# Layer-norm variances, scales and shifts of four blocks on GpSimd instead of VectorE, in a graph-network kernel

## The chip, the cores and the metric

One core of a Trainium2 chip runs the whole program. The metric is the time on the device in microseconds (us), as the median of several executions. A profile is one more execution, taken by the hardware profiler. TensorE (PE), VectorE (DVE), ScalarE (ACT) and GpSimd (POOL) each work through their own list of instructions in order; SyncE (SP) issues most of the DMAs. Engines meet only at semaphores.

## The reference

The input `x` has 100,000 rows (nodes) of 128 float32 values. 150,000 directed edges (100,000 of them self loops) are given by `src` and `dst`.

```python
h = relu(layernorm(x))                          # mean and variance of each row, eps 1e-5
for l in 1, 2, 3:                               # three SAGE layers, relu after the first two
    mean = segment_sum(h[src], dst) / max(deg, 1)
    h = mean @ Wl[l] + bl[l] + h @ Wr[l]
x = x + h
h = relu(layernorm(x))
for l in 1, 2, 3:                               # three GCN layers, relu after the first two
    agg = segment_sum((h @ W[l])[src] * norm_src, dst)
    h = agg * norm_dst + b[l]
return x + h
```

There are two layer norms: one over the input, and one over the sum behind the third SAGE layer.

## The kernel before, in words

The rows are cut into 196 blocks of 512 nodes. One block fills a tile of 128 partitions x 512 values, four nodes to a partition. Four blocks with consecutive numbers 4t to 4t+3 are a *group*; there are 49 groups. The program makes seven passes over all blocks: the first pass (NORM) with the first layer norm, then SAGE1 to SAGE3, then GCN1 to GCN3. SAGE3 has the second layer norm in it. The change touches NORM and SAGE3 alone.

Each engine's work in a pass is a list of stages `(ahead, function)` that `for_ring` turns into a loop. In step n an engine takes the list from left to right and does each function for block n + ahead. So a list fixes by hand how far ahead of the oldest block each operation runs, and in which order the operations of one step stand. Eight blocks are in flight, so buffers with a number r repeat every eight blocks, and a value per group is kept in two copies q (as `var0`, `var1`).

**The layer norm of a group.** For every block VectorE takes statistics (`bn_stats`, L1192, four instructions for the four nodes of a partition): for each half of a row's values a count, a mean and a squared deviation. Once per group, small operations on tiles of 128 x 16 combine them:

- `differ` (L1204, L1205): difference `dif` and sum `tot` of the halves' means
- `square` (L1211): `var` = dif x 32 x dif, in one instruction with two multiplications
- `add_square` (L1218, twice): adds the squared deviations of both halves to `var`
- on ScalarE, `deviation` (L701): `std` = sqrt(var/128 + eps)
- `invert` (L1226): `scale` = 1/std
- `scale_out` (L1232, in SAGE3 alone): `scale` times `norm_src`
- `find_shift` (L1242): `shift` = tot x -0.5 x scale, in one instruction

ScalarE's `finish` (L712) then writes relu(row x scale + shift) for the four blocks, SyncE stores these results, and the row buffer is free for the load of a block eight further on (L428).

**NORM.** Besides the statistics VectorE builds the 0/1 tiles from which TensorE counts degrees: two of 784 columns for each block (L1056) and one of 512 (L1051), and adds up a small sum from PSUM (L1065). GpSimd does nothing in this pass.

**SAGE3.** For each block GpSimd issues two gathers (L635) of the source rows of the extra edges. TensorE sums them by target with a 0/1 tile from VectorE (L1279) and VectorE adds the two sums to a ring (L1316). TensorE multiplies by the weights, ScalarE scales the product (`prod_out`, L693), VectorE adds the second product (`combine`, L1173), and the rows of `x` are added (the residual): for even blocks on VectorE (L1184), for odd ones on GpSimd (`odd_residual`, L644). VectorE's statistics of an odd block wait for GpSimd's addition. The order of the stages before, in one step:

```python
# VectorE, SAGE3
stages = [(7, load_starts), (6, fold_margin), (7, add_first), (1, l_differ), (9, onehots), (1, l_square), (7, add_second),
          (1, l_add(0)), (3, l_combine), (1, l_add(1)), (0, l_invert), (2, l_residual), (0, l_scale), (2, l_statistics),
          (0, l_shift)]
# ScalarE, SAGE3
stages = [(4, l_deviation), (14, rows_out_t), (15, stage_idx), (7, l_prod_out), (0, l_finish)]
# GpSimd, SAGE3
for_ring(pool, [(0, odd_residual), (8, gather)] if ph == SAGE3 else [(0, gather)])
```

## Time and profile before

| | |
|---|---|
| median of 3 runs | 4519.63 us (4506.67 to 4522.5) |
| time of the profiled execution | 4523.99 us |
| its span | 4522.1 us |
| mean granted TensorE clock | 0.937 of full speed |
| PE, DVE, ACT, POOL busy | 85%, 86%, 74%, 58% of the span |
| NORM, first statistics to last 0/1 tile of VectorE | 250.7 to 716.0 us |
| SAGE3, first to last addition of GpSimd (L644) | 2046.6 to 2836.4 us |

The busy shares are means over seven unlike passes. What a change to NORM or SAGE3 is worth has to be read from these two stretches.

### The profile page before, as it was taken

To read this page: it belongs to the slowest core of one execution; us is meant where nothing else is said; L and a number is where in the kernel's file an instruction comes from. 1 tells how busy PE (TensorE), PEld (TensorE's weight loads), DVE (VectorE), ACT (ScalarE), POOL (GpSimd) and SP (SyncE) were. 2 spreads that over 40 slices of the span, in tenths; PEclk is the share of its full clock that TensorE was granted. 3 is DMA by queue.
4 is the path that set the end of the run, shared out by engine and by line. 5 is a ranking of instruction groups with operands and counts; after the bars stand their busy time and mean duration, and the time that the engine had idled before them with its cause. 6 is when DMAs were issued, how large, how long until landed. Compare 5 with 4: busy or idle time off the path is not lost.

```text
span 4522.1 us, 133429 instructions
## 1 busy us (share of the span) xinstructions
PE 3844.9 (85%) x25907; PEld 3135.2 (69%) x25907; DVE 3872.1 (86%) x10321; ACT 3357.3 (74%) x9803; POOL 2625.3 (58%) x2478
## 2 busy tenths in 40 slices
PE   0056667999998999999999999699998999888888
PEld 0011115999998999987777777577777777777776
DVE  7999998888887888888889999588886888699998
ACT  0046667999997999977889888677776777666666
POOL 2000003666665666657667776577777777677776
PEclk9975557999999999999999999899999999999999
DMA  2046666666665666658989898788877888799998
GB/s 67 0 156 219 219 220 192 205 204 205 204 195 182 206 205 205 206 180 258 286 272 293 285 289 281 222 252 250 250 236 231 250 251 248 224 311 320 323 320 289
DMA packets 594775, 1041.48 MB, mean 230 GB/s; under 512 B 127956, under 2 KB 129684, under 8 KB 594699
## 3 DMA queue, kind: packets, MB, share of 16 engines
q1 hardware_dynamic: 518283, 883.84, 58.2%
q0 software_dynamic: 76416, 156.83, 15.1%
q8 instruction: 24, 0.39, 0.0%
q14 instruction: 52, 0.43, 0.0%
HBM read 628.11 MB, written 412.67 MB: 230 GB/s over the span
## 4 chain that ended last, share of the span: by engine, by line
PE 34%; DVE 24%; issue 18%; DMA 8%; DVEq 7%; POOL 5%; ACT 3%; SPq 1%; ACTq 1%; POOLq 0%
PE bank L1567 11%; PE bank L1574 7%; POOL slot_rows L635 4%; DMA slot_rows<-h_b,idx_four 4%; DVE bn L1192 4%; PE bank L1599 4%; DMA slot_rows<-h_a,idx_four 3%; DVE ring L1316 3%; PE bank L1581 3%; PE bank L1582 3%; DVE xt_sb L1056 2%; DVEq L1291 2%; DVE part L1173 2%; DVE onehot L1279 2%; PE bank L1570 2%
## 5 line engine op out<-in xcount | busy, mean ns | idle before, releaser
L635 POOL DMA_INDIRECT slot_rows<-h_a,idx_four x1176 | 1205.7, 1025 | 1167.8 <-issue 1136.7
L635 POOL DMA_INDIRECT slot_rows<-h_b,idx_four x1176 | 1235.4, 1051 | 534.0 <-issue 490.2
L1316 DVE TENSOR_TENSOR ring<-ring,bank 128x368 f32 x2352 | 1254.6, 533 | 273.0 <-PE bank L1582 158.9
L1279 DVE TENSOR_SCALAR onehot<-cst,slot_place 128x368 fp32r<-128x368 f32 x2352 | 900.3, 424 | 0.3 <-DVE wb L1130 0.2
L1599 PE MATMUL bank<-cst,x_rows 128*128 128x128 f32 x4704 | 721.9, 278 | 74.6 <-DMA x_rows<-h_b 52.5
L693 ACT ACTIVATE part<-bank,inv_deg 128x128 f32<-128x128 f32 x2352 | 678.3, 379 | 125.6 <-PE bank L1574 116.3
L754 ACT COPY ring<-bank 128x512 f32<-128x512 f32 x1176 | 717.2, 610 | 35.8 <-PE bank L1599 35.8
L1581 PE MATMUL bank<-onehot,slot_hi 128*128 128x368 f32 x1960 | 732.8, 374 | 10.4 <-issue 5.6
L1567 PEld LDWEIGHTS bank<-w_l,ring 128*128 128x128 f32 x4704 | 594.3, 192 | 137.1 <-issue 74.5
L1567 PE MATMUL bank<-w_g,ring 128*128 128x128 f32 x4704 | 684.2, 289 | 0.0
L1567 PE MATMUL bank<-w_l,ring 128*128 128x128 f32 x4704 | 637.2, 279 | 44.5 <-DVE ring L1328 36.9
L761 ACT CAST slot_hi<-slot_rows 128x256 fp32r<-128x256 f32 x980 | 418.5, 427 | 338.1 <-DMA slot_rows<-h_b,idx_four 182.7
L1567 PEld LDWEIGHTS bank<-w_g,ring 128*128 128x128 f32 x4704 | 571.7, 192 | 135.6 <-issue 135.6
L1582 PE MATMUL bank<-onehot,slot_lo 128*128 128x368 f32 x1960 | 647.2, 330 | 0.0
L1574 PEld LDWEIGHTS bank<-w_r,xt_sb 128*128 128x128 f32 x4704 | 622.8, 193 | 23.8
L1599 PEld LDWEIGHTS bank<-cst,x_rows 128*128 128x128 f32 x4704 | 566.6, 144 | 82.8 <-DMA x_rows<-h_b 56.7
L1574 PE MATMUL bank<-w_r,xt_sb 128*128 128x128 f32 x4704 | 623.4, 275 | 0.0
L1286 DVE TENSOR_TENSOR slot_lo<-slot_rows,slot_hi 128x256 fp32r<-128x256 f32 x980 | 411.4, 420 | 246.1 <-ACT slot_hi L761 215.4
L723 ACT ACTIVATE result<-bank,norm_both 128x128 f32<-128x128 f32 x1568 | 446.3, 367 | 16.9 <-PE bank L1567 16.6
L1173 DVE TENSOR_TENSOR part<-part,bank 128x512 f32<-128x512 f32 x588 | 398.4, 678 | 13.1 <-ACT part L693 13.0
L1581 PEld LDWEIGHTS bank<-onehot,slot_hi 128*128 128x128 f32 x1960 | 373.2, 190 | 14.3 <-issue 13.4
L1582 PEld LDWEIGHTS bank<-onehot,slot_lo 128*128 128x128 f32 x1960 | 375.1, 191 | 0.0
(176 smaller groups left out, 4615.7 us busy)
## 6 DMA issues: line engine op xcount, KB each, us to landing
h_a<-result SPq DMA_DIRECT2D x588, 256.0 KB
x_rows<-h_a SPq DMA_DIRECT2D x588, 256.0 KB
h_b<-result SPq DMA_DIRECT2D x588, 256.0 KB
x_rows<-h_b SPq DMA_DIRECT2D x588, 256.0 KB
res_rows<-x SPq DMA_DIRECT2D x198, 256.0 KB
res_rows<-residual SPq DMA_DIRECT2D x196, 256.0 KB
out<-result SPq DMA_DIRECT2D x195, 256.0 KB
keys<-x SPq DMA_DIRECT2D x192, 256.0 KB, 3.4
```

The lines of the kernel that those rows point to most:

```text
L635: pool.indirect_dma_start(slot_rows[k][:, j, :], None, H_IN[ph][:, :], bass.IndirectOffsetOnAxis(ap=idx_four[r // UN][:, k * PAIR + j:k * ...
L693: last_op = act.activation(part[k][:, at], prod[k % 2][:, at], ACT.Copy, scale=factor[:, bass.ds(b * RPP + i, 1)])
L723: last_op = act.activation(result[k][:, at], prod[k % 2][:, at], ACT.Relu, scale=norm_both[:, bass.ds(b * RPP + i, 1)])
L754: act.copy(ring[:, :, r * P:(r + 1) * P], x_t[k % 2][:, :].rearrange("d (i p) -> d i p", i=RPP))\
L1173: dve.tensor_tensor(part[k][:, :], part[k][:, :], prod_x[k % 2][:, :], ALU.add).then_inc(s["combined"], 1)
L1279: last_op = dve.tensor_scalar(onehot[k][:, j, :], place_iota, slot_place[:, bass.ds(b * PAIR + j, 1)], None, ALU.is_equal)
L1316: return dve.tensor_tensor(at, at, slot_banks(ph, k)[j][:, 0:WIN].rearrange("d (i p) -> d i p", i=RPP), ALU.add)
L1567: last_op = pe.matmul(prod[k % 2][:, at], sums[i], w[:, :], start=ph in SAGES, stop=True, skip_group_check=ph in GCNS)
L1574: last_op = pe.matmul(prod_x[k % 2][:, at], x_cols[:, at], w_r[l][:, :], start=False, stop=True, skip_group_check=True)
L1581: pe.matmul(banks[j][:, 0:WIN], slot_hi[k][:, j, :], onehot[k][:, j, :], start=True, stop=False)
L1582: return pe.matmul(banks[j][:, 0:WIN], slot_lo[k][:, j, :], onehot[k][:, j, :], start=False, stop=True)
L1599: last_op = pe.transpose(x_t[k % 2][:, at], x_rows[k][:, at], ident)
```

## The change

GpSimd takes over `differ`, `square`, `add_square`, `scale_out` and `find_shift`, in both passes. VectorE keeps the statistics and the reciprocal, ScalarE the square root. `square` and `find_shift`, one instruction with two multiplications each before, become two instructions each, the second by a tile that holds a constant (`quarter`, `minus_half`). That makes eight instructions per group in NORM (from six on VectorE) and nine in SAGE3 (from seven). In SAGE3 GpSimd's steps are also moved by two: `odd_residual` and `gather` keep their distance of eight blocks, and the new stages stand around them.

```diff
+        quarter, minus_half = sb("quarter", [P, UN * RPP]), sb("minus_half", [P, UN * RPP])
...
+            def differ(ph, t, r):
+                if r % UN == UN - 1:
+                    q = r // UN
+                    mean_a, mean_b, _, _ = halves(q)
+                    pool.wait_ge(s_moments, nth([NORM, SAGE3], ph, t, UN - 1))
+                    pool.tensor_tensor(dif[q][:, :], mean_a, mean_b, ALU.subtract).then_inc(s_dif, 1)
+                    pool.tensor_tensor(tot[q][:, :], mean_a, mean_b, ALU.add).then_inc(s_dif, 1)
...
+                    pool.wait_ge(s_dif, group_done(ph, t) * 2)
+                    pool.tensor_tensor(var[q][:, :], dif[q][:, :], dif[q][:, :], ALU.mult).then_inc(s_square, 1)
+                    pool.wait_ge(s_square, group_done(ph, t) * 2 - 1)
+                    pool.tensor_tensor(var[q][:, :], var[q][:, :], quarter[:, :], ALU.mult).then_inc(s_square, 1)
...
+                    pool.wait_ge(ready, group_done(ph, t) * (2 if n == 0 else 1))
+                    pool.tensor_tensor(var[q][:, :], var[q][:, :], halves(q)[2 + n], ALU.add).then_inc(done_now, 1)
...
+                    pool.wait_ge(s_inverse, group_done(ph, t))
+                    pool.tensor_tensor(scale[q][:, :], scale[q][:, :], norm_src[:, bass.ds(t * (UN * RPP), UN * RPP)], ALU.mult)\
+                       .then_inc(s_scaled, 1)
...
+                    pool.tensor_tensor(shift[q][:, :], tot[q][:, :], scale[q][:, :], ALU.mult).then_inc(s_product, 1)
+                    pool.wait_ge(s_product, group_done(ph, t))
+                    pool.tensor_tensor(shift[q][:, :], shift[q][:, :], minus_half[:, :], ALU.mult).then_inc(s_rstd, 1)
...
+                for_ring(pool, [(0, variance), (0, scales)])
...
-                for_ring(pool, [(0, odd_residual), (8, gather)] if ph == SAGE3 else [(0, gather)])
+                for_ring(pool, [(0, scales), (2, odd_residual), (10, gather), (1, variance)] if ph == SAGE3 else [(0, gather)])
...
-                    stages = [(0, n_invert), (1, n_differ), (2, n_statistics), (0, n_shift), (1, n_square), (1, count_tile(0)), (1, n_add(0)),
-                              (0, add_degrees), (1, n_add(1)), (1, count_tile(1))]
+                    stages = [(0, n_invert), (2, n_statistics), (1, count_tile(0)), (0, add_degrees), (1, count_tile(1))]
...
-                    stages = [(7, load_starts), (6, fold_margin), (7, add_first), (1, l_differ), (9, onehots), (1, l_square), (7, add_second),
-                              (1, l_add(0)), (3, l_combine), (1, l_add(1)), (0, l_invert), (2, l_residual), (0, l_scale), (2, l_statistics),
-                              (0, l_shift)]
+                    stages = [(7, load_starts), (6, fold_margin), (7, add_first), (9, onehots), (7, add_second),
+                              (3, l_combine), (0, l_invert), (2, l_residual), (2, l_statistics)]
```

The instructions as they stand on VectorE in NORM, around the reciprocal of a group, before (ISA and REGISTER_ALU rows are waits and address sums; L1056 and L1065 build and add counts):

```order
L1218 TENSOR_TENSOR var1<-var1,bn61 128x16
L1063 REGISTER_ALU
L1065 ISA
L1065 TENSOR_TENSOR deg_wide<-deg_wide,bank4 128x24
L1218 TENSOR_TENSOR var1<-var1,bn61 128x16
L1056 ISA
L1056 TENSOR_SCALAR xt_sb3<-iota16,wa 128x784
L1225 ISA
L1226 RECIPROCAL scale1<-std1 128x16
L1192 BN_STATS bn60<-res_rows1 128x6 x4
L1242 SCALAR_TENSOR_TENSOR shift1<-tot1,scale1 128x16
```

And on VectorE at the same place after the change:

```order
L1141 REGISTER_ALU
L1143 ISA
L1143 TENSOR_TENSOR deg_wide<-deg_wide,bank4 128x24
L1134 ISA
L1134 TENSOR_SCALAR xt_sb3<-iota16,wa 128x784
L1276 REGISTER_ALU
L1278 ISA
L1279 RECIPROCAL scale1<-std1 128x16
L1270 BN_STATS bn60<-res_rows1 128x6 x4
```

The two additions and the shift have left VectorE's list; the reciprocal still stands two steps behind the last statistics of its group.

On VectorE in SAGE3, from `combine` to the statistics of an odd block (here `res_rows1`), before:

```order
L1173 TENSOR_TENSOR part2<-part2,bank6 128x512
L1225 ISA
L1226 RECIPROCAL scale1<-std1 128x16
L1232 ISA
L1232 TENSOR_TENSOR scale1<-scale1,norm_src 128x16
L1192 BN_STATS bn60<-res_rows1 128x6 x4
L1242 SCALAR_TENSOR_TENSOR shift1<-tot1,scale1 128x16
```

The same place on VectorE after the change:

```order
L1251 TENSOR_TENSOR part2<-part2,bank6 128x512
L1276 REGISTER_ALU
L1278 ISA
L1279 RECIPROCAL scale1<-std1 128x16
L1270 BN_STATS bn60<-res_rows1 128x6 x4
```

The reciprocal still stands ahead of the statistics of the odd block, whose rows GpSimd has to finish first.

On GpSimd in SAGE3, around the addition to an odd block's rows (`keys`, `part1`), before (DMA rows are gathers):

```order
L632 ISA
L635 DMA slot_rows0<-h_a,idx_four1 128x128 x2
L642 ISA
L643 ISA
L644 TENSOR_TENSOR keys<-keys,part1 128x512
L632 REGISTER_ALU
L635 DMA slot_rows1<-h_a,idx_four1 128x128 x2
```

The same place on GpSimd after the change (the two gathers into `slot_rows0` and the first four operations of the variance stand just ahead of it):

```order
L645 TENSOR_TENSOR var0<-var0,bn60 128x16 x2
L651 ISA
L651 TENSOR_TENSOR scale0<-scale0,norm_src 128x16
L658 REGISTER_ALU
L661 TENSOR_TENSOR shift0<-tot0,scale0 128x16
L663 TENSOR_TENSOR shift0<-shift0,minus_half 128x16
L708 ISA
L709 ISA
L710 TENSOR_TENSOR keys<-keys,part1 128x512
L698 REGISTER_ALU
L701 DMA slot_rows1<-h_a,idx_four1 128x128 x2
```

The whole variance, and behind it scale and shift with their wait for the reciprocal (L651 ISA), now stand between the gathers of one block and the addition for the odd block, with the following gathers behind that.

## Rows read from the trace of the kernel before

**Rows 1.** Stretches: length; busy PE, PEld, DVE, ACT, POOL; PEclk; DMA share; GB/s

```profile
300.00:700.00 400.00, 257.55 (x1014) 74.93 (x1013) 392.68 (x1643) 276.26 (x715) 0.00 (x0) 0.52 0.68 221
2150.00:2800.00 650.00, 609.82 (x3943) 493.15 (x3942) 584.29 (x1855) 577.66 (x1661) 453.37 (x396) 0.99 0.91 287
```

**Rows 2.** Timeline of NORM: start us, us, engine, line [idle before, releaser]

```profile
500.02 0.25 DVE L1226 RECIPROCAL scale<-std 128x16 f32<-128x16 f32 x1 [0.22 <-ACT std L701]
...
501.16 6.26 ACT L712 ACTIVATE result<-keys,shift,scale 128x128 f32<-128x128 f32 x16 [1.39 <-DVE shift L1242]
...
502.34 0.86 DVE L1192 BATCH_NORM_STATS2 bn<-res_rows 128x6 f32<-128x128 f32 x4
...
503.12 0.67 DVE L1051 TENSOR_TENSOR xt_sb<-place_pq,iota 128x512 f16<-128x512 f16 x1
...
504.47 0.86 DVE L1192 BATCH_NORM_STATS2 bn<-res_rows 128x6 f32<-128x128 f32 x4
...
509.02 0.31 ACT L701 ACTIVATE std<-var,eps 128x16 f32<-128x16 f32 x1 [1.59 <-DVE var L1218]
...
509.47 0.25 DVE L1226 RECIPROCAL scale<-std 128x16 f32<-128x16 f32 x1
```

**Rows 3.** DMA issues in 300 to 700 us: KB each, median us to landing

```profile
keys<-x SPq DMA_DIRECT2D x84, 256.0 KB, 3.4
```

**Rows 4.** Groups in 2150 to 2800 us: count, busy us, mean ns, idle before

```profile
L635 POOL DMA_INDIRECT slot_rows<-h_a,idx_four x317 | 326.0, 1028 | 84.5 <-issue 77.4
```

**Rows 5.** Timeline of VectorE in SAGE3

```profile
2426.30 0.18 DVE L1204 TENSOR_TENSOR dif<-bn 128x16 f32<-128x16 f32 x1
2426.39 0.18 DVE L1205 TENSOR_TENSOR tot<-bn 128x16 f32<-128x16 f32 x1
...
2428.50 0.17 DVE L1218 TENSOR_TENSOR var<-var,bn 128x16 f32<-128x16 f32 x1
...
2431.73 0.68 DVE L1173 TENSOR_TENSOR part<-part,bank 128x512 f32<-128x512 f32 x1
2432.33 0.24 DVE L1226 RECIPROCAL scale<-std 128x16 f32<-128x16 f32 x1
...
2432.81 0.86 DVE L1192 BATCH_NORM_STATS2 bn<-keys 128x6 f32<-128x128 f32 x4
```

**Rows 6.** Timeline of GpSimd in SAGE3

```profile
2413.23 1.58 POOL L644 TENSOR_TENSOR res_rows<-res_rows,part 128x512 f32<-128x512 f32 x1 [0.93 <-DVE part L1173]
2414.96 1.01 POOL L635 DMA_INDIRECT slot_rows<-h_a,idx_four  x1 [0.15 <-issue]
...
2418.88 0.99 POOL L635 DMA_INDIRECT slot_rows<-h_a,idx_four  x1 [0.31 <-issue]
2421.47 1.64 POOL L644 TENSOR_TENSOR res_rows<-res_rows,part 128x512 f32<-128x512 f32 x1 [1.59 <-DVE part L1173]
```

**Rows 7.** Timeline of ScalarE in SAGE3

```profile
2428.71 0.31 ACT L701 ACTIVATE std<-var,eps 128x16 f32<-128x16 f32 x1 [1.09 <-DVE var L1218]
...
2429.87 1.16 ACT L693 ACTIVATE part<-bank,inv_deg 128x128 f32<-128x128 f32 x4
```

**Rows 8.** Timeline of VectorE and GpSimd in SAGE3, where both want SBUF

```profile
2411.03 0.72 DVE L1279 TENSOR_SCALAR onehot<-cst,slot_place 128x368 fp32r<-128x368 f32 x2
...
2415.22 0.90 DVE L1279 TENSOR_SCALAR onehot<-cst,slot_place 128x368 fp32r<-128x368 f32 x2
...
2421.31 0.68 DVE L1184 TENSOR_TENSOR res_rows<-res_rows,part 128x512 f32<-128x512 f32 x1
...
2460.87 1.27 POOL L644 TENSOR_TENSOR keys<-keys,part 128x512 f32<-128x512 f32 x1 [1.00 <-DMA keys<-x]
```

**Rows 9.** Timeline of GpSimd at the start of the program

```profile
0.26 0.10 POOL L1706 MEMSET const-float32-0.0<- 128x1 f32 x1 [0.26 <-issue]
```

**Rows 10.** TensorE behind a wait in SAGE3: timeline, and the stretch after it

```profile
2266.11 1.56 PE L1567 MATMUL bank<-w_l,ring 128*128 128x128 f32 x8 [1.57 <-DVE ring L1328]
...
2266.50:2269.90 3.40, 3.40 (x18) 3.25 (x18) 3.06 (x8) 1.76 (x5) 1.13 (x2) 0.53 0.89 251
```

More of the change, by code:

```diff
@@ new lines, in group_variance, with group_scales, moments_phase, variance @@
+            def group_variance(ph, t, r):
+                differ(ph, t, r)
+                square(ph, t, r)
+                add_square(ph, t, r, 0)
+                add_square(ph, t, r, 1)
+            def group_scales(ph, t, r):
+                if ph == SAGE3:
+                    scale_out(ph, t, r)
+                find_shift(ph, t, r)
+            def moments_phase(ph):
+                def variance(t, k, r, b, u):
+                    group_variance(ph, t, r)
+                def scales(t, k, r, b, u):
+                    group_scales(ph, t, r)
+                for_ring(pool, [(0, variance), (0, scales)])
@@ L644, in odd_residual, with variance, scales @@
                     pool.tensor_tensor(row_bufs[r], row_bufs[r], part[k][:, :], ALU.add).then_inc(s_res[1], 1)
-                for_ring(pool, [(0, odd_residual), (8, gather)] if ph == SAGE3 else [(0, gather)])
+                def variance(t, k, r, b, u):
+                    group_variance(ph, t, r)
+                def scales(t, k, r, b, u):
+                    group_scales(ph, t, r)
+                for_ring(pool, [(0, scales), (2, odd_residual), (10, gather), (1, variance)] if ph == SAGE3 else [(0, gather)])
             def fast():
+                moments_phase(NORM)
                 for ph in LAYERS:
@@ L652, in general @@
             def general():
+                moments_phase(NORM)
                 for ph in LAYERS:
@@ L671, in general @@
                                                 bounds_check=N - 1, oob_is_err=False).then_inc(s_scat[n], 16)
+                    if ph == SAGE3:
+                        moments_phase(ph)
             if_slots(pool, fast, general)
@@ L859, in begin @@
                 start(dve.memset(eps[:, :], EPS))
+                start(dve.memset(quarter[:, :], D / 4.0))
+                start(dve.memset(minus_half[:, :], -0.5))
                 dve.memset(wb[:, 0:CHW].bitcast(I32), OOB).then_inc(s_clear, 1)
@@ L1193, in statistics @@
                 last_op.then_inc(s_moments, 1)
-            def halves(q):
-                return [bn6[q][:, :, n] for n in (1, 4, 2, 5)]
-            def differ(ph, t, r):
-                if r % UN == UN - 1:
-                    q = r // UN
-                    mean_a, mean_b, _, _ = halves(q)
-                    dve.wait_ge(s_moments, nth([NORM, SAGE3], ph, t, UN - 1))
-                    dve.tensor_tensor(dif[q][:, :], mean_a, mean_b, ALU.subtract).then_inc(s_dif, 1)
-                    dve.tensor_tensor(tot[q][:, :], mean_a, mean_b, ALU.add).then_inc(s_dif, 1)
-            def square(ph, t, r):
-                if r % UN == UN - 1:
-                    q = r // UN
-                    dve.wait_ge(s_dif, group_done(ph, t) * 2)
-                    dve.scalar_tensor_tensor(var[q][:, :], dif[q][:, :], D / 4.0, dif[q][:, :], ALU.mult, ALU.mult).then_inc(s_square, 1)
-            def add_square(ph, t, r, n):
-                if r % UN == UN - 1:
-                    q = r // UN
-                    ready, done_now = ((s_square, s_part_var), (s_part_var, s_var))[n]
-                    dve.wait_ge(ready, group_done(ph, t))
-                    dve.tensor_tensor(var[q][:, :], var[q][:, :], halves(q)[2 + n], ALU.add).then_inc(done_now, 1)
             def invert(ph, t, r):
@@ L1226, in invert @@
                     dve.reciprocal(scale[q][:, :], std[q][:, :]).then_inc(s_inverse, 1)
-            def scale_out(ph, t, r):
-                if r % UN == UN - 1:
-                    q = r // UN
-                    dve.wait_ge(s_inverse, group_done(ph, t))
-                    dve.tensor_tensor(scale[q][:, :], scale[q][:, :], norm_src[:, bass.ds(t * (UN * RPP), UN * RPP)], ALU.mult)\
-                       .then_inc(s_scaled, 1)
-            def find_shift(ph, t, r):
-                if r % UN == UN - 1:
-                    q = r // UN
-                    if ph == SAGE3:
-                        dve.wait_ge(s_scaled, group_done(ph, t) - TURNS)
-                    else:
-                        dve.wait_ge(s_inverse, group_done(ph, t))
-                    dve.scalar_tensor_tensor(shift[q][:, :], tot[q][:, :], -0.5, scale[q][:, :], ALU.mult, ALU.mult).then_inc(s_rstd, 1)
             def norm_phase(counting):
```

61 lines of the change are left out of this document (23 added, 38 removed).

## The prediction

> **What bounds the kernel now.** The busy shares of the whole page mix seven passes, so I first cut out a stretch of each pass that the change touches. In NORM VectorE is busy for 392.7 of 400 us, ScalarE for 276 and TensorE for 258 at about half clock: VectorE is the bound [rows 1]. In SAGE3 TensorE is busy for 610 of 650 us, VectorE for 584, ScalarE for 578, and the DMA engines for 0.91 of the time; GpSimd, at 453, looks like the one with room [rows 1]. That look is what the change rests on, and what has to be tested against the order of the waits.
>
> The second view is the timeline. In NORM a group begins with a reciprocal at 500.02 and the next with one at 509.47, a period of 9.45 us; a block without small operations lasts from 502.34 to 504.47, 2.13 us [rows 2]. In SAGE3 317 gathers in 650 us, eight to a group, make 39.6 groups and a period of 16.4 us [rows 4]. There GpSimd idles in one way only that counts: ahead of its addition for an odd block, 0.93 and 1.59 us, until VectorE has combined the block [rows 6].
>
> **The change in NORM.** Four plain blocks are 8.52 us and the reciprocal holds VectorE for 0.17 more before the statistics behind it can start, together 8.69. So the six small operations and their effects are worth 9.45 - 8.69 = 0.76 us per group, not the sum of their durations: they overlap their neighbours, as `dif` and `tot` do, which start 0.09 us apart at 0.18 us each [rows 5]. Over 48 groups in steady flow (of 49) that is -36 us.
>
> Two things take from it. First the chain: from the end of a group's last statistics (504.47 + 0.86 = 505.33) to its reciprocal (509.47 before, about 3.4 us after the change, since two blocks less the statistics lie between) six operations of GpSimd and the root must fit. ScalarE needs 0.45 us from the start of the root to the reciprocal [rows 2], so GpSimd has about 2.9 us, or 0.48 us for each operation.
>
> What one small operation costs on GpSimd, call it p (duration plus the wait for the one before, on whose result it rests), no row shows. The nearest rows: a memset of 128 x 1 takes 0.10 us [rows 9], the addition of 128 x 512 takes 1.27 us when nothing is in its way [rows 8], and the same kind of operation on VectorE takes 0.18 [rows 5]. On the line through the first two, 16 columns take 0.10 + 1.17 x 16/512 = 0.14 us. With the 0.15 us that GpSimd leaves between its addition and the gather behind it [rows 6] that is 0.29; I take p = 0.30. The lower end is 0.14 (nothing between), the upper end 0.45 (twice VectorE's duration of 0.18, and a gap of 0.09). The addition's 1.27 us would be another end above, but nearly all of it is columns.
>
> Second, the two engines get in each other's way. GpSimd's addition takes 1.64 us when it starts at 2421.47 while VectorE's addition with two SBUF inputs runs until 2421.99 [rows 6, 8]: 0.37 more than the 1.27 of one that is met by VectorE's addition for its first 0.05 us alone. In the other direction VectorE's pair of 0/1 tiles takes 0.90 us rather than 0.72 beside a gather [rows 6, 8]. In NORM VectorE has such an operation under way for about 1.3 of each 2.13 us (the tile of 512 columns with two inputs, 0.67, and two of 784) [rows 2]. If an operation of GpSimd waits for the one under way to end, some of the six wait 0.1 to 0.6 us, and the 2.9 us are just used up; if half of the eight operations each hold up VectorE by 0.1 us, 0.4 us come back. I keep 0.3 of the 0.76 us: 48 x 0.3 = **-15 us**. The bounds are -36 (no contact) and, if GpSimd's chain takes 4.4 us rather than 2.9, a stall of 1.5 us per group against 0.76 saved, +0.74 x 48 = +35.
>
> The Trainium skill ("SBUF — State Buffer", section "SBUF: two separate sides") states that VectorE in a two-port mode or with two SBUF inputs and GpSimd share one port pair as an exclusive lock for a whole instruction. The trace agrees with the 1.64 and 1.27 us. With a proportional sharing instead the sum in NORM would be the whole -36 us; with the lock and a full block for every operation, +35.
>
> The row buffers have to be back in time too: `finish` of a group's first block begins 1.14 us after the reciprocal and takes 6.26/4 = 1.57 us, and the load lands 3.4 us after its issue [rows 2, 3]. That leaves a few tenths in a period of 8.7 us and is no bound at 9.15.
>
> **The change in SAGE3.** VectorE loses 0.09 to 0.10 us for each of `dif`, `tot`, `square`, the two additions and the shift, and between reciprocal and statistics 0.48 - 0.17 = 0.31 us [rows 5]: together 0.87 us per group, -42 us over 48 groups if VectorE alone set the pace. It will not. Read GpSimd's new list from one reciprocal to the next. `scale_out` waits for the reciprocal. Behind it stand two more small operations, then the addition for an odd block, then the gathers of two blocks, the other odd block's addition, the gathers of two more blocks, then the six operations of the next variance. ScalarE's root waits for that variance, and ScalarE's `prod_out` stands behind the root in the same step. VectorE's `combine` waits for `prod_out`, and the next reciprocal stands behind `combine`. That is a closed loop through four queues. Its length:
>
> - reciprocal 0.24 [rows 5] and handover 0.1: 0.34
> - three dependent operations on GpSimd, 3p: 0.90
> - the first addition, VectorE waiting for it and so not in its way: 1.27 [rows 8]
> - four gathers: 2418.88 + 0.99 - 2414.96 = 4.91, and 0.15 ahead of them [rows 6]: 5.06
> - the second addition, sometimes met by VectorE, between 1.27 and 1.64: 1.45
> - four gathers: 5.06
> - the variance, 6p: 1.80, and handover 0.1
> - from the variance's end at 2428.67 to the end of `prod_out` at 2431.03, root and two copies of ScalarE between them [rows 5, 7]: 2.36
> - `combine` to the reciprocal, 2431.73 to 2432.33: 0.60 [rows 5]
>
> The sum is 18.94 us with p = 0.30, or 16.24 + 9p. Before, the loop was open: GpSimd did not wait for the reciprocal, and the variance was VectorE's. Against 16.4 us the loop costs 2.54 us per group, 48 x 2.54 = **+122 us**. With p = 0.14 it is 17.5 and +53; with p = 0.45, 20.3 and +187.
>
> Inside the loop VectorE is seen to wait at two places: at the statistics of the odd block behind each reciprocal, for 3p and the addition, over 2 us, and at `combine`. TensorE's work of 610/39.6 = 15.4 us per group and ScalarE's 14.6 [rows 1] fit into 18.9.
>
> TensorE will however wait for over 1.5 us once per group. Behind a wait of 1.57 us its granted clock was 0.53, near the lower of its levels (1.2 of 2.4 GHz), for 3.4 us, where eight weight products took 1.56 us [rows 10]. Such a stretch costs at most 3.4/2 = 1.7 us of TensorE's work, and 15.4 + 1.7 = 17.1 is still below 18.9: hidden by the wait itself. If the low clock lasts twice as long, that is 18.8, and it begins to add.
>
> Two memsets at the start are some tenths. The sum: 4524.0 (the profiled execution) + 122 - 15 = 4631; the median of the runs lies 4.4 us below that execution, so 4627.
>
> **Rivals.**
>
> *Faster: GpSimd has room, the loop does not close.* It speaks for this that GpSimd is busy for 0.70 of SAGE3 only and VectorE for 0.90 [rows 1]. Then SAGE3 gives -42 and NORM -36: 4442. VectorE sets the pace again where 16.24 + 9p falls under 16.4 - 0.87 = 15.5, which no p above zero does; the whole is no slower from 16.4 + 15/48 = 16.7 downward, p = 0.05. So some link of the loop would have to be shorter than its row. Chance 0.05.
>
> *One wait, not a loop.* VectorE waits at the odd block's statistics alone: 0.34 + 0.90 + 1.27 = 2.5 us from reciprocal to statistics in place of 0.48, less 0.56 saved elsewhere, +1.46 x 48 = +70, and NORM -15: 4575. Against it: GpSimd's own work in a group is by then 2.7 + 2.7 + 10.1 = 15.5 us, and it must still wait for the reciprocal. Chance 0.12.
>
> *TensorE's clock joins in.* Each wait is followed by two or three times as long at 1.2 GHz, TensorE becomes part of the loop, about 20.5 us per group: +197 - 15, 4702. Chance 0.10.
>
> *NORM gives nothing or loses.* The moved work comes back through the shared port: 0 to +35 there, so 4642 to 4677 in all. The Trainium skill ("Perfetto Trace Analysis", section "Optimizing Scalar/DVE Operations") warns that moving work between VectorE and GpSimd may not help for that reason. Chance 0.25, inside the forecast's range or just above.
>
> **How the numbers follow.** The loop forecast with p from 0.2 to 0.4 gives SAGE3 +78 to +165 and NORM -36 to +20: 4560 to 4705, chance 0.73 with NORM's rival mostly inside. The single wait (4575) and the clock (4702) also lie in it; what is left out is the faster case, p over 0.4, and a clock that stays low. I give 4555 to 4715. A measurement of this kernel tells apart about 0.5%, 23 us. Slower by more than that: all cases but the first, and a loop with p near its lower end and NORM at its best (+53 - 36 = +17, chance 0.03): 0.92. Within it 0.03, faster 0.05.
>
> **What would show it.** In SAGE3: a period near 18.9 us; statistics of odd blocks that idle for about 2 us with GpSimd's addition as releaser, and `combine` idle behind ScalarE's `part`; ScalarE idle ahead of the root with GpSimd as releaser; GpSimd busy almost without a gap but for the wait for the reciprocal. In NORM: a period between 8.7 and 9.5 us, and VectorE's operations with two inputs longer than 0.67 where GpSimd's fall on them. Wrong would be: small operations of GpSimd far from 0.3 us, each 0.1 us being worth 43 us; a low clock through SAGE3; a reciprocal in NORM that waits for over a microsecond.

## The result and the profile after

The changed kernel takes 4630.67 us (median of 4 runs, 4629.04 to 4636.01), the kernel before 4521.07 us on the same chip: a ratio of 1.0247 [1.0228, 1.0267], slower. The forecast was 4627. That agreement is luck: it hides three misses that cancel, +37 us in SAGE3, -27 in NORM and -12 outside both, for which the forecast had no term. I read them from the starts of VectorE's reciprocals, one per group, in both traces:

| stretch of the trace | before, us | after, us | difference | forecast |
|---|---|---|---|---|
| NORM, 48 full groups | 455.6 (9.49 each) | 413.8 (8.62 each) | -41.8 | -15 |
| SAGE3, first reciprocal to last | 774.5 (16.33 each) | 933.9 (19.69 each) | +159.4 | +122 |
| everything else | 3292.0 | 3279.7 | -12.3 | 0 |
| span | 4522.1 | 4627.4 | +105.3 | +107 |

(The periods of SAGE3 are means over its 47 full groups; one short group follows. Of the -12.3 us 1 lies ahead of NORM's first reciprocal, 5 between the two stretches, and 6 behind SAGE3's last; why these shrank no run shows.)

The ratios here and below leave out two executions that took far longer than the others of their kernels: one of four of e1 (8339 us) and one of six of e11 (5817 us).

From the page of after, its span, and each engine's busy time, share and instructions over the whole program, in which no engine stands at its limit:

```profile
span 4627.4 us, 133912 instructions
...
PE 3898.1 (84%) x25907; PEld 3180.5 (69%) x25907; DVE 3802.0 (82%) x9686; ACT 3354.7 (72%) x9803; POOL 2834.7 (61%) x3311
```

The stretches of [rows 1] in the changed kernel (same columns), and one behind a wait of TensorE:

```profile
300.00:700.00 400.00, 271.17 (x1098) 86.90 (x1098) 388.84 (x1457) 302.17 (x778) 136.67 (x363) 0.55 0.73 239
2150.00:2800.00 650.00, 552.89 (x3291) 443.47 (x3291) 466.04 (x1313) 482.41 (x1386) 422.71 (x624) 0.93 0.77 238
...
2417.25:2420.65 3.40, 3.40 (x15) 3.25 (x16) 3.08 (x7) 0.82 (x3) 2.78 (x3) 0.50 0.88 196
```

In NORM VectorE is as full as before, but with more blocks in the 400 us: it is still the bound. In SAGE3 all engines and the DMA queues have room, VectorE 466 of 650 us against 584 before. No engine is the bound; that leaves a chain through several of them, which the experiments test. GpSimd, which got the work, is busy for less of the stretch than before (423 us against 453), since each group takes longer; per group its work rose from 11.4 to 12.8 us.

**NORM.** Timeline of the changed kernel, GpSimd and VectorE at the end of one group (as [rows 2]):

```profile
502.68 0.23 DVE L1279 RECIPROCAL scale<-std 128x16 f32<-128x16 f32 x1
...
507.83 0.66 DVE L1129 TENSOR_TENSOR xt_sb<-place_pq,iota 128x512 f16<-128x512 f16 x1
507.98 0.61 POOL L629 TENSOR_TENSOR dif<-bn 128x16 f32<-128x16 f32 x1 [4.47 <-DVE bn L1270]
508.42 0.41 DVE L1134 TENSOR_SCALAR xt_sb<-iota,wa 128x784 f16<-128x784 f16 x1
508.56 0.37 POOL L630 TENSOR_TENSOR tot<-bn 128x16 f32<-128x16 f32 x1
...
509.71 1.00 POOL L645 TENSOR_TENSOR var<-var,bn 128x16 f32<-128x16 f32 x2
...
511.31 0.23 DVE L1279 RECIPROCAL scale<-std 128x16 f32<-128x16 f32 x1
```

The group takes 8.63 us, which is four blocks and nothing for the moved operations. GpSimd's six need 510.71 - 507.98 = 2.73 us: a difference that takes 0.22 us when nothing is in its way takes 0.61 here, ending as VectorE's tile of 512 columns ends. It then gets in although VectorE's next tile is already under way. VectorE does not pay for that. The group of its 512-column tiles over the whole trace (busy us, mean ns), after:

```profile
L1129 DVE TENSOR_TENSOR xt_sb<-place_pq,iota 128x512 f16<-128x512 f16 x196 | 129.8, 662 | 0.0
```

Before they took 677 ns on average, and the tiles of 784 columns went from 417 to 406: these operations are, if anything, shorter now.

**SAGE3.** Timeline of the changed kernel over one round of the loop and the start of the next (as [rows 5 to 7]), all engines that take part:

```profile
2394.23 0.22 POOL L651 TENSOR_TENSOR scale<-scale,norm_src 128x16 f32<-128x16 f32 x1 [4.08 <-DVE scale L1279]
...
2395.01 1.27 POOL L710 TENSOR_TENSOR res_rows<-res_rows,part 128x512 f32<-128x512 f32 x1
...
2401.44 1.28 POOL L710 TENSOR_TENSOR res_rows<-res_rows,part 128x512 f32<-128x512 f32 x1
...
2407.98 0.26 POOL L629 TENSOR_TENSOR dif<-bn 128x16 f32<-128x16 f32 x1
...
2409.10 0.53 POOL L645 TENSOR_TENSOR var<-var,bn 128x16 f32<-128x16 f32 x2
2409.67 0.31 ACT L777 ACTIVATE std<-var,eps 128x16 f32<-128x16 f32 x1 [4.56 <-POOL var L645]
...
2410.35 0.59 ACT L830 COPY ring<-bank 128x512 f32<-128x512 f32 x1
2410.82 1.15 ACT L769 ACTIVATE part<-bank,inv_deg 128x128 f32<-128x128 f32 x4
2411.14 0.54 DVE L1338 TENSOR_TENSOR ring<-ring,bank 128x368 f32 x1 [2.12 <-ACT ring L830]
...
2412.69 0.68 DVE L1251 TENSOR_TENSOR part<-part,bank 128x512 f32<-128x512 f32 x1
2413.29 0.24 DVE L1279 RECIPROCAL scale<-std 128x16 f32<-128x16 f32 x1
2413.71 0.22 POOL L651 TENSOR_TENSOR scale<-scale,norm_src 128x16 f32<-128x16 f32 x1 [4.08 <-DVE scale L1279]
2414.01 0.22 POOL L661 TENSOR_TENSOR shift<-tot,scale 128x16 f32<-128x16 f32 x1
...
2414.51 1.26 POOL L710 TENSOR_TENSOR keys<-keys,part 128x512 f32<-128x512 f32 x1
2415.80 0.87 DVE L1270 BATCH_NORM_STATS2 bn<-keys 128x6 f32<-128x128 f32 x4 [2.28 <-POOL keys L710]
2415.92 1.03 POOL L701 DMA_INDIRECT slot_rows<-h_a,idx_four  x1
...
2417.25 2.07 PE L1554 MATMUL bank<-w_l,ring 128*128 128x128 f32 x8 [3.54 <-DVE ring L1350]
```

GpSimd idles 4.08 us ahead of the scale. ScalarE idles 4.56 us ahead of the root, then copies the ring; VectorE waits 2.12 us for that copy and runs the end of the block up to the reciprocal; and 2.28 us more for the odd block's rows. TensorE waits 3.54 us for VectorE's fold of the ring (L1350), which stands behind those statistics once in two groups; the eight products behind it take 2.07 us instead of 1.05, at a granted clock of 0.50, which is 1.2 of 2.4 GHz. The chain of waits of the changed kernel from 2150 to 2800 us (who waits, for whom: us in total, times, longest):

```profile
POOL scale L651 <- DVE scale L1279: 139.1, 33, 5.3
ACT std L777 <- POOL var L645: 93.8, 33, 4.7
...
PE bank L1554 <- DVE ring L1350: 56.6, 16, 3.5
DVE ring L1338 <- ACT ring L830: 56.5, 42, 2.1
DVE bn L1270 <- POOL res_rows L710: 38.5, 17, 2.3
DVE bn L1270 <- POOL keys L710: 36.4, 16, 2.3
```

There are 33 groups in the stretch: the first two rows are in every one, TensorE's wait is in every second, and the odd block's wait (17 + 16) in every one.

### The profile page after: what moved, and what is told of

It is laid out like the page before. It is cut to its first block, busy times and chain, and to the rows that moved or that the text cites. A ratio compares the mean times of both kernels' runs of the same rounds, so it can differ in the third digit from the quotient of the medians.

```text
span 4627.4 us, 133912 instructions
## 1 busy us (share of the span) xinstructions
PE 3898.1 (84%) x25907; PEld 3180.5 (69%) x25907; DVE 3802.0 (82%) x9686; ACT 3354.7 (72%) x9803; POOL 2834.7 (61%) x3311
## 4 chain that ended last, share of the span: by engine, by line
PE 37%; issue 22%; DVE 13%; POOL 11%; DMA 8%; DVEq 4%; ACT 3%; POOLq 1%; SPq 1%; ACTq 1%
PE bank L1554 12%; POOL slot_rows L701 8%; PE bank L1561 8%; PE bank L1586 5%; DMA slot_rows<-h_b,idx_four 4%; PE bank L1568 3%; PE bank L1569 3%; DMA slot_rows<-h_a,idx_four 3%; DVE bn L1270 3%; DVE ring L1338 2%; PE bank L1557 2%; DVE xt_sb L1134 2%; ACT part L769 1%; DVEq L1313 1%; PE bank L1510 1%
## 5 line engine op out<-in xcount | busy, mean ns | idle before, releaser
L1554 PEld LDWEIGHTS bank<-w_l,ring 128*128 128x128 f32 x4704 | 614.0, 197 | 180.1 <-issue 122.3
L1554 PE MATMUL bank<-w_l,ring 128*128 128x128 f32 x4704 | 656.1, 284 | 89.8 <-DVE ring L1350 81.8
L1561 PEld LDWEIGHTS bank<-w_r,xt_sb 128*128 128x128 f32 x4704 | 638.0, 197 | 25.9
L1561 PE MATMUL bank<-w_r,xt_sb 128*128 128x128 f32 x4704 | 637.1, 279 | 0.0
```

What stands on the lines that cost most here:

```text
L1554: last_op = pe.matmul(prod[k % 2][:, at], sums[i], w[:, :], start=ph in SAGES, stop=True, skip_group_check=ph in GCNS)
L1561: last_op = pe.matmul(prod_x[k % 2][:, at], x_cols[:, at], w_r[l][:, :], start=False, stop=True, skip_group_check=True)
```

## The experiments

Ratios are to the kernel before on the same chip, with their 95% interval. Periods are means over full groups in each kernel's profile; "half" is the time between the second reciprocal of SAGE3 and its last but one in which TensorE's granted clock was about half (before: 13.7 us).

| kernel | what differs | ratio | NORM / SAGE3 us per group | half, us |
|---|---|---|---|---|
| before | | 1 | 9.49 / 16.33 | 14 |
| the change | | 1.0247 [1.0228, 1.0267] | 8.62 / 19.69 | 130 |
| e1 | NORM part alone | 0.9912 [0.9882, 0.9942] | 8.62 / 16.47 | 14 |
| e2 | SAGE3 part alone | 1.0344 [1.0322, 1.0366] | 9.44 / 19.57 | 116 |
| e3 | SAGE3's variance alone | 1.0090 [1.0069, 1.0111] | 9.44 / 17.15 | 27 |
| e4 | SAGE3's scale and shift alone | 1.0292 [1.0267, 1.0317] | 9.44 / 19.15 | 130 |
| e5 | three more operations in the loop | 1.0330 [1.0309, 1.0350] | 8.62 / 20.50 | 133 |
| e6 | root behind ScalarE's copies | 1.0137 [1.0116, 1.0158] | 8.62 / 18.77 | 99 |
| e7 | odd addition ahead of the scale | 1.0168 [1.0148, 1.0187] | 8.62 / 18.98 | 17 |
| e8 | variance ahead of one block's gathers | 1.0070 [1.0049, 1.0090] | 8.62 / 18.09 | 55 |
| e9 | e6, e7 and e8 together | 1.0104 [1.0089, 1.0119] | 8.62 / 18.38 | 65 |
| e10 | e9 with the scales on VectorE | 1.0047 [1.0033, 1.0062] | 8.62 / 17.55 | 55 |
| e11 | e1 with e6's order | 0.9940 [0.9925, 0.9956] | 8.62 / 16.88 | 58 |
| e12 | e1, eight more operations in NORM | 0.9908 [0.9887, 0.9930] | 8.63 / 16.56 | 17 |

### The two passes apart, and the two halves of SAGE3's part

For e1 to e4 the change's code stands behind three flags; where one is False, VectorE does that part as before.

```diff
+NORM_ON_POOL, VARIANCE_ON_POOL, SCALES_ON_POOL = True, False, False    # e1
+NORM_ON_POOL, VARIANCE_ON_POOL, SCALES_ON_POOL = False, True, True     # e2
+NORM_ON_POOL, VARIANCE_ON_POOL, SCALES_ON_POOL = False, True, False    # e3
+NORM_ON_POOL, VARIANCE_ON_POOL, SCALES_ON_POOL = False, False, True    # e4
```

> The first pass as in the change, SAGE3 as before. Three theories are told apart by the first runs. Loop: in SAGE3 a chain reciprocal, GpSimd, ScalarE, VectorE closes and sets 19.6 us per group in place of 16.3; in the first pass nothing waits. One wait: the whole cost of SAGE3 is VectorE's wait of 2.3 us for the addition of the odd block behind each reciprocal. Port: GpSimd's small operations hold up VectorE where both want SBUF. Loop and one wait expect the first pass to keep its 42 us (period 8.63 us against 9.51) and SAGE3 to be as before: 4479 us, ratio 0.991. Port expects the same saving only if it is SAGE3's own; the first pass has most contact, so a loss elsewhere would show here as 4500 or more.

> SAGE3 as in the change, the first pass as before. Loop: the two passes are independent, SAGE3 costs what the whole change costs plus the 42 us of the first pass: 4521 + 152 = 4673 us, ratio 1.033 to 1.034, period in SAGE3 19.6 us. If the 42 us were given back later by SAGE3 (rows or buffers in another state), the ratio would be nearer to 1.025.

Both came as expected, and they add up: -0.88% and +3.44% make +2.56%, against 2.47% measured for both. NORM's part alone is faster than before and than the change; SAGE3's part carries the whole loss and more.

> In SAGE3 GpSimd works out the variance alone; scale and shift stay on VectorE, the first pass is as before. Loop: GpSimd no longer waits for a reciprocal, the chain is open, VectorE is rid of five operations at 0.09 to 0.10 us: -0.47 us per group, -23 us, 4498 us (ratio 0.995). One wait: the same. Port: no gain or a loss, 4521 to 4550, since six of the nine small operations are still on GpSimd.

Missed: 1.0090, not 0.995. With the scales on VectorE GpSimd waits for no reciprocal, and I took the loop to be open. It is not. The timeline of e3 in SAGE3, over one round of another loop:

```profile
2405.77 0.54 DVE L1419 TENSOR_TENSOR ring<-ring,bank 128x368 f32 x1 [1.91 <-ACT ring L848]
...
2412.34 0.68 DVE L1269 TENSOR_TENSOR part<-part,bank 128x512 f32<-128x512 f32 x1
...
2413.11 1.65 POOL L728 TENSOR_TENSOR keys<-keys,part 128x512 f32<-128x512 f32 x1 [2.27 <-DVE part L1269]
...
2421.28 0.54 POOL L657 TENSOR_TENSOR var<-var,bn 128x16 f32<-128x16 f32 x2
...
2421.84 0.31 ACT L795 ACTIVATE std<-var,eps 128x16 f32<-128x16 f32 x1 [2.98 <-POOL var L657]
...
2422.52 0.59 ACT L848 COPY ring<-bank 128x512 f32<-128x512 f32 x1
...
2423.33 0.54 DVE L1419 TENSOR_TENSOR ring<-ring,bank 128x368 f32 x1 [2.10 <-ACT ring L848]
```

The variance stands behind four gathers on GpSimd, these behind an odd block's addition, and that waits for VectorE's combine, as before. So the root comes 3 us late, and the ring copy behind it stops VectorE once in each group, for 1.7 us on average and 2.1 at most. That is a second way round, with no reciprocal in it: from VectorE's ring addition to its combine and GpSimd's addition 7.34 us, that addition and four gathers 6.75, the variance 1.98, root and ring copy up to the next such ring addition 1.49, together 17.56 us in the round shown; the mean period is 17.15.

> In SAGE3 GpSimd works out scale and shift alone; the variance stays on VectorE, the first pass is as before. VectorE still waits for scale, shift, shift and the addition of the odd block behind each reciprocal, but the variance does not hang on GpSimd's gathers. Loop: reciprocal to statistics is 2.5 us in place of 0.48, less 0.08 for the shift, at most +1.95 us per group, about 18.3 us, +95 us: 4616 us (1.021). One wait (it is the whole cost of SAGE3 in the change): +150 and the variance's saving lost, 4690 us (1.037).

Between the two: 19.15 us a group. The chain of waits of e4 from 2150 to 2800 us:

```profile
POOL scale L663 <- DVE scale L1297: 189.3, 34, 7.6
ACT part L787 <- PE bank L1676: 87.5, 37, 4.3
...
DVE bn L1288 <- POOL keys L728: 38.7, 17, 2.3
```

GpSimd's three operations behind the reciprocal by themselves do most of the harm: 2.82 us a group, +2.9%, where both halves together do +3.4%. The variance is on VectorE here, so the loop through GpSimd's variance is open; what is left is VectorE's wait of 2.3 us for the odd block's addition, and the waits of TensorE and ScalarE behind it. ScalarE's `prod_out` waits for TensorE, which is at half clock for 130 us. How much of e4 is the clock and how much the wait no run separates. So e4 does not speak for the loop, and taken alone it would fit a single wait with a high price. But e6 and e8 below keep this wait in full (79.5 and 79.6 us in the stretch) and take 18.77 and 18.09 us a group, so 19.15 is not what the wait costs in the change. Why e4 is slower than they are stays open.

### The price of an operation on GpSimd

```diff
                     pool.tensor_tensor(var[q][:, :], var[q][:, :], quarter[:, :], ALU.mult).then_inc(s_square, 1)
+                    if ph == SAGE3:
+                        for m in range(3):
+                            pool.wait_ge(s_square, 2 * pool_groups(ph, t) + extra_before(ph, t) + m)
+                            pool.tensor_tensor(var[q][:, :], var[q][:, :], ones[:, 0:UN * RPP], ALU.mult).then_inc(s_square, 1)
```

> The change, and in SAGE3 three more multiplications by ones in GpSimd's variance, each waiting for the one before (0.30 us each). Loop: the period of SAGE3 grows by all of it, 3 x 0.30 = 0.9 us, 19.6 to 20.5, +43 us: 4674 us, ratio to the kernel before 1.034. One wait, port: GpSimd idles for 4 us ahead of each reciprocal, so 0.9 us more of work ahead of that costs nothing: 4631 us (1.025).

The period rose by 0.81 us, 0.27 for each operation, as a closed loop asks (1.0330 against the 1.034 expected). If VectorE's single wait had set the pace, nothing would have come of it, since these stand in none of its waits. Groups of lines of e5, 2150 to 2800 us:

```profile
L659 POOL TENSOR_TENSOR var<-var,ones 128x16 f32<-128x16 f32 x93 | 25.0, 269 | 7.3
...
L804 ACT ACTIVATE std<-var,eps 128x16 f32<-128x16 f32 x31 | 9.5, 307 | 121.2 <-POOL var L666 121.2
```

ScalarE's idle time ahead of the root is 121.2/31 = 3.9 us, against 93.8/33 = 2.8 in the change.

### Three links of the loop, each shortened

```diff
-                    stages = [(4, l_deviation), (14, rows_out_t), (15, stage_idx), (7, l_prod_out), (0, l_finish)]
+                    stages = [(14, rows_out_t), (15, stage_idx), (4, l_deviation), (7, l_prod_out), (0, l_finish)]   # e6
-                for_ring(pool, [(0, scales), (2, odd_residual), (10, gather), (1, variance)] if ph == SAGE3 else [(0, gather)])
+                for_ring(pool, [(2, odd_residual), (0, scales), (10, gather), (1, variance)] if ph == SAGE3 else [(0, gather)])   # e7
+                for_ring(pool, [(0, scales), (2, odd_residual), (10, gather), (2, variance)] if ph == SAGE3 else [(0, gather)])   # e8
```

> The change, with ScalarE's root behind its two copies of the step instead of ahead of them, in SAGE3. Loop, with the copy into the ring as its link (root, copy, VectorE's first ring addition, tile, second addition, combine, reciprocal: 3.66 us from the variance's end): the copy no longer waits for the variance, what is left is root, prod_out, combine, 2.05 us, so up to -1.6 us per group, -50 to -77 us: 4555 to 4580 us. Loop with prod_out as its link (as predicted, 2.36 + 0.60 us): -1.0 us per group, 4583. One wait: no change, 4631.

It gained 0.92 us a group. That is less than the ring copy as the link allowed for (-1.6) and near what `prod_out` as the link gave (-1.0), so the size does not tell the two apart. The waits do: in the stretch from 2150 to 2800 us VectorE's ring additions wait 12.0 us for the ring copy, where they waited 56.5 in the change, and `combine` waits 2.9 us for `prod_out` in e6 and has no such wait in the change there. So the link between ScalarE and VectorE in the change was the ring copy. Why only 0.92 us came of it stays open.

> The change, with GpSimd's addition for the odd block ahead of scale and shift in its step instead of behind them, in SAGE3. VectorE's wait of 2.3 us behind each reciprocal is gone. Loop: one addition, 1.27 us, leaves the loop: 19.6 to 18.3 us, -61 us: 4570 us (1.011). One wait: all of SAGE3's cost goes, 3.3 us per group: 4475 us.

VectorE's wait at the odd statistics is all but gone (8 us in the stretch against 75), and TensorE's half clock with it (17 us), yet the period falls by 0.71 only. This wait alone cannot have been the bound of the change: that theory falls here. It is also less than the 1.27 us of the addition that left the loop. Groups of the gathers (busy us, mean ns | idle before), the change first, then e7, both from 2150 to 2800 us:

```profile
L701 POOL DMA_INDIRECT slot_rows<-h_a,idx_four x261 | 267.9, 1026 | 71.6 <-issue 60.1 <-PE bank L1570 5.5 <-DVE part L1251 1.5
```

```profile
L719 POOL DMA_INDIRECT slot_rows<-h_a,idx_four x270 | 292.6, 1084 | 86.2 <-issue 85.9 <-PE bank L1685 0.3
```

Eight gathers a group at 58 ns more are 0.46 us, and GpSimd's idle time ahead of them rose by 0.35 us a group; together that is more than the missing 0.56. The gathers are longer for what VectorE does as they start. Of the 366 in e7's full groups 55 start while VectorE adds two SBUF tiles (L1280) and take 1.33 us, 83 start during a 0/1 tile (L1382) and take 1.11, and the rest take 1.00 to 1.03. In the change only 21 start beside such an addition (1.11 us).

> The change, with GpSimd's variance one step earlier, ahead of the gathers of one block, in SAGE3. Loop: the two gathers (2.6 us) move into the time in which GpSimd waits for the reciprocal and leave the loop: 17.0 us, and VectorE with its wait of 2.3 us needs 17.5: -2.1 us per group, -100 us: 4530 us (1.002). One wait: no change, 4631.

1.60 us a group, the largest of the three, and short of the 2.1 forecast and of the 2.6 us that the two gathers passed take. GpSimd's variance now waits itself for VectorE's statistics in every second group or so. The chain of waits of e8, 2150 to 2800 us:

```profile
POOL dif L641 <- DVE bn L1288: 16.8, 16, 2.4
```

### All together, and what was left out

```diff
+                for_ring(pool, [(2, odd_residual), (0, scales), (10, gather), (2, variance)] if ph == SAGE3 else [(0, gather)])   # e9, with e6's order on ScalarE
+                for_ring(pool, [(2, odd_residual), (10, gather), (2, variance)] if ph == SAGE3 else [(0, gather)])   # e10, SCALES_ON_POOL False, e6's order
+                for_ring(pool, [(0, odd_residual), (8, gather)] if ph == SAGE3 else [(0, gather)])   # e11: e1 with e6's order
```

> The change with all three moves in SAGE3: addition of the odd block ahead of scale and shift, variance one step earlier, root behind the copies. Loop: the savings of the three single moves (0.9, 0.7 and 1.6 us of the 19.67 us per group) add up until VectorE's own work, 15.5 us, sets the pace: about 16.5 us, as before the change, and with the first pass's 42 us the whole is 4478 us, ratio 0.990. One wait: 4475 with the first of them already. If the three hide behind one another, 17.5 us per group or more, 4530.

Missed, and by much: the three gains sum to 3.2 us a group and together give 1.31, less than e8 alone. The chain of waits of e9, 2150 to 2800 us, and below it the group of VectorE's 0/1 tiles in that stretch and two lines of the timeline:

```profile
POOL slot_rows L719 <- issue: 104.9, 277, 2.1
...
ACT result L806 <- POOL shift L675: 59.2, 33, 2.6
...
PE bank L1685 <- DMA slot_rows<-h_a,idx_four: 43.1, 19, 2.9
```

```profile
L1382 DVE TENSOR_SCALAR onehot<-cst,slot_place 128x368 fp32r<-128x368 f32 x278 | 171.2, 656 | 0.0
...
2433.12 2.07 DVE L1382 TENSOR_SCALAR onehot<-cst,slot_place 128x368 fp32r<-128x368 f32 x2
...
2433.38 1.27 POOL L728 TENSOR_TENSOR keys<-keys,part 128x512 f32<-128x512 f32 x1
```

Ahead of the gathers GpSimd idles 104.9 us that no releaser explains (60.1 in the change), TensorE waits for gathers that land late, and ScalarE's `finish` for the shift; the last two waits come to 1.3 and 0.8 us in the change.

The last block shows what is new on VectorE. Its 0/1 tiles take 656 ns on average, 426 in the kernel before and in the change: 63 of the 366 in e9's full groups take over 1 us (1.74 on average, where the median is 0.41), and each of these ends 0.22 us behind the end of GpSimd's 128 x 512 addition. The pair shown, 2.07 us instead of 0.73, holds one of them. Most of them begin while a gather is being issued, with the addition close behind it (0.02 to 0.03 us), and VectorE gets in only behind both. In the kernel before there is no such tile and in the change one, as there the addition mostly runs while VectorE waits for it or beside its statistics. In 21 of the 47 groups two tiles are held up, and in most of these VectorE stands idle for less than 2 of the 18.66 us. Over the pass the time held comes to 1.8 us a group, nearly all that lies between the 16.5 expected and the 18.38 measured. That is an upper bound, as some of it falls where VectorE would have waited anyway; no run takes it away by itself. (e7 has 33 such tiles, 1.1 us a group, but there VectorE waits 3.4 us a group for the ring copy in any case.)

> First pass on GpSimd; in SAGE3 the variance on GpSimd one step early, scale and shift on VectorE, root behind the copies. GpSimd never waits for a reciprocal. Loop: nothing closes and the variance is no longer late (that cost 0.8 us per group with the variance alone on GpSimd in its first place), VectorE is rid of 0.47 us per group: 15.9 us, -20 us, and the first pass -42: 4459 us, ratio 0.986. If the variance is still late or the gathers are held up by VectorE, 16.5 us: 4487.

> First pass on GpSimd; SAGE3 all on VectorE as before, with ScalarE's root behind its two copies. VectorE sets the pace of SAGE3, ScalarE's wait for the variance is 1.6 us per group and its copies were nearly always ready: 0 to -0.3 us per group. -42 to -57 us: 4464 to 4479 us, ratio 0.988 to 0.991. It also tells how much of the next kernel's gain would be the root's place alone.

Both missed upward. e11 shows one reason: with an open loop e6's order costs 0.41 us a group (16.88 against 16.47). VectorE's reciprocal does not wait in any full group, so the later root is not in its way. ScalarE's `prod_out` waits for TensorE instead. The chain of waits of e11, 2150 to 2800 us:

```profile
ACT part L787 <- PE bank L1677: 36.9, 26, 2.5
```

In e1 that row is 9.5 us. Half clock occurs in 17 of e11's 47 full groups, which take 18.04 us on average, and in 4 of e1's, which take 17.88; the other groups take 16.22 and 16.34. So the whole loss lies in groups in which TensorE ran at half clock for a while; what made it wait there no run isolates. What helps a closed loop can hurt an open one, and a part of why e9 and e10 fell short may be e6's order. In e10 another part is the held 0/1 tiles: 42 of them, at most 1.2 us a group of the 1.65 between 15.9 and 17.55. How the two share the rest stays open.

### Does GpSimd's work cost VectorE anything in NORM?

```diff
+                    if ph == NORM:
+                        for m in range(8):
+                            pool.wait_ge(s_more, 8 * t + m + 1)
+                            pool.tensor_tensor(more[m % 2][:, :], more[(m + 1) % 2][:, :], quarter[:, :], ALU.mult).then_inc(s_more, 1)
```

> First pass on GpSimd with eight more multiplications of GpSimd per group on tiles of their own, behind the shift (they change no result); SAGE3 as before. Port: each operation of GpSimd that meets a VectorE operation with two inputs or two-port mode holds it up by about 0.05 to 0.1 us, as the prediction had it: +0.4 us per group, period 9.0 us, 4500 us (ratio 0.995). If GpSimd slips in between without holding up VectorE: period 8.63 as without them, 4479 (0.991).

The ratio is that of e1 within the intervals. Stretch 300 to 700 us of e12:

```profile
300.00:700.00 400.00, 274.65 (x1096) 86.94 (x1096) 388.68 (x1456) 301.13 (x776) 254.57 (x715) 0.53 0.73 239
```

GpSimd works 254.6 us instead of 136.7, and VectorE has the same 1456 or 1457 instructions in the same 389 us. Sixteen small operations cost it no more than eight: nothing that can be measured.

## Why the prediction was right in its number and where it was wrong, step by step

**NORM, predicted -15 (bounds -36 to +35), measured -42.** The step that failed is "if half of the eight operations each hold up VectorE by 0.1 us, 0.4 us come back. I keep 0.3 of the 0.76 us". Nothing comes back (e12); the saving is 9.49 - 8.62 = 0.87 us a group. It is even over the bound: I had taken one group of 9.45 for the mean of 9.49, and 8.69 for what remains where 8.62 does. The first half of the contact was right: GpSimd's operations do wait for VectorE's, up to the end of the one under way, and the 2.73 us of their chain fit into the 2.9 worked out; the reciprocal waits in two of 49 groups, the first and the last (1.6 us in all). The rule that I set against the row (the Trainium skill, "SBUF — State Buffer", section "SBUF: two separate sides": whichever starts first holds the pair and the other is fully blocked) agrees with GpSimd's side, 0.61 for 0.22 us. Of a block on VectorE's side these small operations show nothing, 662 against 677 ns; GpSimd's additions of 128 x 512 show it plainly in e7, e9 and e10, where 138 0/1 tiles were held to 0.22 us behind the addition's end. So the rival that NORM gives nothing falls, and with it the warning that the offload might not help: in NORM it does, by 0.9%.

**SAGE3, predicted +2.54 us a group, measured +3.36.** The mechanism, a closed loop through GpSimd, ScalarE and VectorE, is what e5, e6, e7 and e8 show, each of which changes one link and moves the period. The terms, read from the timeline above, from the scale at 2394.23 to the scale at 2413.71:

| link | predicted | measured | from |
|---|---|---|---|
| three operations | 0.90 | 0.78 | 2394.23 to 2395.01 |
| first addition | 1.27 | 1.27 | to 2396.28 |
| gap and four gathers | 5.06 | 5.16 | to 2401.44 |
| second addition | 1.45 | 1.28 | to 2402.72, not lengthened by VectorE |
| gap and four gathers | 5.06 | 5.26 | to 2407.98 |
| variance and handover | 1.90 | 1.69 | to 2409.67 |
| root to reciprocal | 2.96 | 3.62 | to 2413.29 |
| reciprocal and handover | 0.34 | 0.42 | to 2413.71 |
| sum | 18.94 | 19.48 | |

Groups in which TensorE has no long wait take 19.55 us, near that sum. p is right: 2414.01 - 2413.71 = 0.30. Seven links were together put 0.12 too long. The step that failed is "from the variance's end to the end of `prod_out`", then "`combine` to the reciprocal": `combine` does not wait for `prod_out`. ScalarE's ring copy holds up VectorE's first ring addition, and between that and the reciprocal lie a tile, a second ring addition and the combine. That link is 0.66 us longer than I put it, 31 us over 47 groups. My own rows had it: the variance ended at 2428.67 and the reciprocal began at 2432.33, 3.66 us later [rows 5]. By taking `combine` to start where `prod_out` ends I left out the 0.70 us between the two (2431.03 to 2431.73).

The rival of **TensorE's clock** comes in by a little at most. Every second group has the wait of 3.54 us at the fold and half clock behind it, and from 2157 to 2792 us such groups take 20.13 us on average, the others 19.55. Over the pass the mean is 19.69, so this is worth at most 0.14 to 0.29 us a group, 7 to 14 us. It may be less: in the kernel before, every second group, the one with the fold, is longer by 0.75 us too (16.70 against 15.95), and only four of them had half clock. The remaining 0.07 us is the base, 16.33 rather than 16.4.

**One wait, not a loop** (4575) falls by e5 and e7 as what sets the pace of the change. e8 speaks against it too, as it keeps the wait and is 1.60 us a group faster. The price of 1.46 us a group was not shown to be right: e8 loses 1.76 to the kernel before and e4 2.82, each with more half clock than before. **No loop** (4442) falls by the period itself. Of the marks named, GpSimd's addition as releaser of the odd statistics (2.28 us), ScalarE's idle time ahead of the root, and GpSimd's idle time at the scale (4.08 us) were there, and the period came at 19.7, not 18.9; `combine` waiting for `part` was not there. In NORM neither mark came: the period of 8.62 lies below 8.7 to 9.5, and VectorE's operations with two inputs are not longer than 0.67.

The version that beats both kernels is e1, the NORM part alone: 0.9912, against 1.0247 for the change (e12, which is e1 with work that nothing uses, can't be told from it).

## What to carry to other kernels

An engine with idle time is not an engine that can answer soon. Before work is moved to an in-order queue, write down what stands ahead of it there and what waits for its result, and follow that until it comes back to itself; if it does, the sum round the loop is the least that the period can be, however free each engine looks. Then look for the next bound: taking links out of this loop gave back 0.92, 0.71 and 1.60 us a group, each less than the link was put at, and all three together 1.31. Moving work also moves where two engines meet: in e9 GpSimd's additions fell on VectorE's 0/1 tiles and held up 63 of them. The same operations gained 0.9% where GpSimd had nothing else queued and lost 3.4% where they stood among additions and gathers. And a change to one link of a loop that helps should be tried again once the loop is open: e6's order gained 0.9 us a group in the one and cost 0.4 in the other.

## What the runs showed of the hardware

- GpSimd's 128 x 16 operation takes 0.22 us by itself and 0.30 from start to start where each rests on the one before. Beside VectorE it waits to the end of the operation under way (0.61, 0.37 us) and then gets in between two that follow each other without a gap.
- Eight or sixteen such operations a group leave VectorE's 8.62 us unchanged. GpSimd's addition of 128 x 512 does hold VectorE up: in e7, e9 and e10 the 138 0/1 tiles of 128 x 368 that took over 1 us instead of 0.41 all ended 0.22 us behind such an addition's end. 116 of them had begun during the gather ahead of it, which ended 0.02 to 0.03 us before the addition began, and they did not get in between the two. VectorE's statistics, its combines and its ring additions, which read a PSUM bank or one tile, kept their durations beside the same additions (0.28, 0.68 and 0.53 us).
- A gather's issue on GpSimd takes 1.33 us when it starts during VectorE's addition of two SBUF tiles, 1.11 during a 0/1 tile, and 1.00 to 1.03 otherwise (e7).
- Behind TensorE's wait of 3.54 us the granted clock was 0.50 for 3.4 us, and eight products took 2.07 us, not 1.05. Where the wait was gone (e7), half clock fell from 130 to 17 us in the pass.
